# New engine orders in a kernel of one transformer layer, with three pairs' mean squares taken by VectorE's statistics

### Which function is being tuned?

```python
x = x + layernorm(attention_block(layernorm(x)))
x = x + layernorm(feed_forward(layernorm(x)))

# attention_block, for each token, 16 heads of 8 components:
xn = rms(x, g1); Q, K, V = xn @ Wq.T, xn @ Wk.T, xn @ Wv.T
kv1 = einsum('bshe,bshd->bsed', elu(K)[first half], V) * SCALE     # the same with the second half: kv2
w1 = einsum('bshe,bsed->bshd', elu(Q)[first half], kv1)            # the same with the second half: w2
attn = (1 - LAMBDA_INIT) * rms(w1 - lmb * w2, g2)
attn = rms(attn, g3) + attn
out = gelu(attn @ W1.T) @ W2.T + attn

# feed_forward, hidden width 512, weights of -1, 0 and 1:
h = silu(x @ w1.T * s1) * (x @ w2.T * s2)
h = gelu(h @ h1.T * sh1); h = gelu(h @ h2.T * sh2)
return h @ w3.T * s3
```

### What does the change do?

- GpSimd takes the products of keys and values of tiles 1, 3 and 7 in place of 1, 3 and 5, and the second products of tiles 3 and 7 in place of 3, 5 and 7; VectorE takes the others.
- The mean square of the attention block's result of pairs 0, 1 and 3 is taken by VectorE, with `bn_stats` and `bn_aggr` straight from the bank, where ScalarE took it with `Square` and an accumulator for all four pairs. Pair 2 stays on ScalarE. `rstd("attn")` then adds only the epsilon for these pairs.
- TensorE transposes the first pair ahead of `spread_rows`, which spreads the row of constants over the partitions, and the second pair ahead of the first pair's query and key matmuls.
- VectorE takes the statistics of all four pairs of the input before it scales the first.
- All the orders (TensorE, ScalarE, VectorE, GpSimd) and the banks are new; idle matmuls are 28 calls where they were 37. Two semaphores of the last normalisation are made one.

```diff
-    KV_PRODUCTS_ON_POOL = (1, 3, 5)
-    W_PRODUCTS_ON_POOL = (3, 5, 7)
+    KV_PRODUCTS_ON_POOL = (1, 3, 7)
+    W_PRODUCTS_ON_POOL = (3, 7)
+    BLOCK_STATS_ON_DVE = (0, 1, 3)
...
     IDLE_MATMULS = {
-        ("rows", 0): 14, ("x_t", 0): 4, ("qk", 0): 2, ("x_t", 2): 3, ("token", 3): 10, ("f1", 0, 0): 4,
+        ("x_t", 0): 12, ("token", 2): 10, ("xn2_t", 0): 2, ("f1", 0, 0): 4,
     }
...
             def rstd(name, p):
-                pool.wait_ge(stats_ready[name], p + 1)
+                if name == "attn" and p in BLOCK_STATS_ON_DVE:
+                    pool.wait_ge(block_stats_ready, BLOCK_STATS_ON_DVE.index(p) + 1)
+                elif name == "attn":
+                    pool.wait_ge(stats_ready[name], len([q for q in range(p + 1) if q not in BLOCK_STATS_ON_DVE]))
+                else:
+                    pool.wait_ge(stats_ready[name], p + 1)
                 eps = LN_EPS * EPS / (1.0 + EPS) if name == "in" else LN_EPS
-                if name in ln_ss:
+                if name == "attn" and p in BLOCK_STATS_ON_DVE:
+                    nc.gpsimd.tensor_scalar(ln_arg[name][:, pair(p)], block_stats[:, pair(p), 1], eps, None, ALU.add
+                                            ).then_inc(arg_ready[name], 1)
...
             constants(); masks(); scales(); rstd("in", 0); reorder("v"); rstd("in", 1); rstd("in", 2)
-            rstd("in", 3); kv_products(1); scale_w3(); kv_products(3); centre_w23(); kv_products(5); w_products(3)
-            w_products(5); token_gain(0); w_products(7); rstd("attn", 0); rstd("attn", 1); rstd("mid", 0)
-            rstd("mid", 1); tokens(2); low("gate", 0, 0); rstd("attn", 2); rstd("attn", 3); low("gate", 0, 3)
-            rstd("mid", 2); rstd("mid", 3); low("h1", 0, 1); rstd("ffn", 0); rstd("ffn", 1); low("h1", 2, 1)
-            low("gate", 3, 2); rstd("ffn", 2)
+            rstd("in", 3); scale_w3(); kv_products(1); kv_products(3); centre_w23(); w_products(3); kv_products(7)
+            token_gain(0); tokens(0); w_products(7); rstd("attn", 0); rstd("attn", 1); token_squares(2)
+            rstd("mid", 0); rstd("mid", 1); token_gain(2); low("gate", 0, 0); rstd("attn", 2); low("gate", 0, 1)
+            low("gate", 0, 2); low("gate", 0, 3); rstd("mid", 2); normalise_mid(2); low("gate", 1, 1)
+            rstd("attn", 3); low("h1", 0, 2); low("h1", 0, 3); low("h1", 0, 0); rstd("mid", 3); normalise_mid(3)
+            low("h1", 1, 1); low("gate", 3, 0); low("h1", 2, 0); rstd("ffn", 0); rstd("ffn", 1); rstd("ffn", 2)
...
-            load_table(EXP_AND_LN); reorder("q"); reorder("k"); copy_rows(); copy_x_t(0); lambda_exp(); relu(0)
-            v_copy(1); exp(0); copy_x_t(1); rests(0); v_copy(3); relu(1); exp(1); relu(2); rests(1); v_copy(5)
-            exp(2); copy_x_t(3); rests(2); relu(3); exp(3); kv_copy(3); squares(0); head_ln(0); head_exp(0)
-            squares(1); token_squares(0); copy_kv_t(2); head_ln(1); token_ln(0); head_exp(1); kv_copy(5)
-            token_exp(0); token_squares(1); copy_kv_t(3); token_ln(1); token_exp(1); load_table(GELU_AND_TANH); kv_copy(7)
-            squares(2); mlp_gelu(0); mlp_gelu(1); load_table(EXP_AND_LN); block_squares(0); head_ln(2); head_exp(2)
-            squares(3); token_squares(2); block_squares(1); head_ln(3); mid_squares(0); head_exp(3); token_ln(2)
...
+            load_table(EXP_AND_LN); reorder("q"); reorder("k"); copy_x_t(0); copy_rows(); lambda_exp(); relu(0)
+            v_copy(1); exp(0); copy_x_t(2); relu(1); v_copy(3); exp(1); copy_x_t(3); rests(0); relu(2); relu(3)
+            exp(2); exp(3); copy_kv_t(0); rests(1); copy_kv_t(1); rests(2); kv_copy(3); v_copy(7); squares(0)
+            copy_kv_t(2); head_ln(0); head_exp(0); token_squares(0); squares(1); token_ln(0); head_ln(1)
+            token_exp(0); head_exp(1); copy_kv_t(3); token_squares(1); kv_copy(7); squares(2); token_ln(1)
+            token_exp(1); load_table(GELU_AND_TANH); mlp_gelu(0); squares(3); mlp_gelu(1); load_table(EXP_AND_LN); head_ln(2)
+            head_ln(3); head_exp(2); head_exp(3); mid_squares(0); token_squares(3); mid_squares(1); token_ln(2)
+            token_ln(3); token_exp(2); token_exp(3); load_table(GELU_AND_TANH); tanh(0, 0); mlp_gelu(2); tanh(0, 1)
+            tanh(0, 2); tanh(0, 3); xn2_high(1); block_squares(2); mlp_gelu(3); high("gate", 0, 1)
...
+            def block_squares(p):
+
+                dve.wait_ge(block_ps, p + 1)
+                for t in tiles(p):
+                    last = nc.vector.bn_stats(block_parts[:, t, :], tile_of(bank("block", p), t))
+                last.then_inc(parts_ready, 1)
+
+                dve.wait_ge(parts_ready, PAIRS + BLOCK_STATS_ON_DVE.index(p) + 1)
+                for t in tiles(p):
+                    last = nc.vector.bn_aggr(block_stats[:, t, :], block_parts[:, t, :])
+                last.then_inc(block_stats_ready, 1)
+
...
-            stats_in(0); stats_in(1); scale_in(0); stats_in(2); stats_in(3); lambda_products(); scale_in(1)
-            lambda_fold(); scale_in(2); elu(0); copy_x_t(2); kv_products(0); scale_in(3); elu(1); kv_products(2)
-            copy_kv_t(0); w23_sums(); elu(2); w_products(0); copy_kv_t(1); w_products(1); kv_products(4)
-            w_products(2); elu(3); gain_columns(); kv_products(6); heads(0); kv_products(7); heads(1)
-            w_products(4); flag(); token_gain(1); tokens(0); tokens(1); w_products(6); heads(2); block_residual(0)
-            block_residual(1); heads(3); token_squares(3); normalise_mid(0); token_gain(2); xn2_high(0); xn2_low(0)
-            token_gain(3); normalise_mid(1); tokens(3); silu(0, 0); silu(0, 1); gate(0, 0); silu(0, 2); gate(0, 1)
...
+            stats_in(0); stats_in(1); stats_in(2); stats_in(3); scale_in(0); scale_in(1); scale_in(2); copy_x_t(1)
+            lambda_products(); gain_columns(); scale_in(3); lambda_fold(); elu(0); kv_products(0); elu(1)
+            w23_sums(); kv_products(2); elu(2); elu(3); kv_products(4); w_products(0); w_products(1)
+            kv_products(5); w_products(2); flag(); kv_products(6); heads(0); w_products(4); w_products(5); heads(1)
+            w_products(6); token_gain(1); tokens(1); block_squares(0); block_squares(1); block_residual(0)
+            heads(2); heads(3); block_residual(1); normalise_mid(0); xn2_high(0); xn2_low(0); token_gain(3)
+            tokens(2); tokens(3); normalise_mid(1); silu(0, 0); gate(0, 0); silu(0, 1); high("gate", 0, 0)
...
-            spread_rows(); transpose_x(0); qk(0); v(0); transpose_x(1); transpose_x(2); v(1); qk(1); qk(2)
-            kv_transposes(0); kv_transposes(1); transpose_x(3); v(2); kv_transposes(2); kv_fold(0)
-            kv_transposes(3); qk(3); v(3); kv_fold(1); w_transposes(0); w_transposes(1); kv_transposes(4)
-            head_sums(0); w_transposes(2); w_transposes(3); kv_transposes(5); head_sums(1); token_sums(0)
-            kv_fold(2); kv_transposes(6); kv_transposes(7); token_sums(1); total_rests(); w_transposes(4)
-            kv_fold(3); w_transposes(5); mlp_up(0); mlp_up(1); head_sums(2); mlp_down(0); w_transposes(6)
-            w_transposes(7); mlp_down(1); head_sums(3)
+            transpose_x(0); spread_rows(); transpose_x(1); qk(0); v(0); transpose_x(2); qk(1); v(1); transpose_x(3)
+            v(2); qk(2); qk(3); kv_transposes(0); kv_transposes(1); kv_transposes(2); kv_fold(0); kv_transposes(3)
+            v(3); kv_transposes(4); kv_fold(1); w_transposes(0); w_transposes(1); total_rests(); kv_transposes(5)
+            head_sums(0); w_transposes(2); w_transposes(3); kv_transposes(6); kv_fold(2); token_sums(0)
+            head_sums(1); kv_transposes(7); w_transposes(4); kv_fold(3); w_transposes(5); token_sums(1); mlp_up(0)
+            head_sums(2); w_transposes(6); w_transposes(7); mlp_up(1); mlp_down(0); head_sums(3); mlp_down(1)
...
             def with_ffn(exact):
-                token_sums(2); token_sums(3); transpose_xn2(0); up("f1", 0, 0, exact); up("f1", 0, 1, exact)
-                up("f1", 0, 2, exact); up("f2", 0, 0, exact); up("f2", 0, 1, exact); up("f2", 0, 2, exact)
-                up("f1", 0, 3, exact); mlp_up(2); transpose_xn2(1); mlp_up(3); up("f2", 0, 3, exact); mlp_down(2)
...
+                token_sums(2); token_sums(3); transpose_xn2(0); up("f1", 0, 0, exact); up("f2", 0, 0, exact)
+                up("f2", 0, 1, exact); mlp_up(2); up("f1", 0, 1, exact); up("f1", 0, 2, exact)
+                up("f1", 0, 3, exact); transpose_xn2(1); mlp_down(2); up("f2", 0, 2, exact); up("f2", 0, 3, exact)
+                mlp_up(3); hidden("h1", 0, 0, 0, 1, exact); up("f2", 1, 0, exact); up("f1", 1, 0, exact)
```

More of the change, by code:

```diff
@@ L39, in layer_program @@
     BANK_USES = [
[L40 to L43, removed]
[6 rows of a table removed]
[L50 to L53, removed]
[5 rows of a table removed]
+        [("x_t", 0), ("x_t", 3), ("kv_t", 1), ("head", 0), ("attn", 2), ("f2", 0, 1), ("f1", 1, 1), ("f2", 1, 1),
+         ("h1", 1, 0), ("f1", 2, 3), ("y", 0), ("h2", 2, 0), ("h2", 3, 3)],
```

(99 more changed lines are left out.)

69 lines of the change are left out of this document (2 added, 67 removed), and 23 rows, old and new, of the table BANK_USES.

### What did one profiled run look like?

One profiled execution on the slowest core, in us unless ns is written; L12 is line 12 of the kernel. 1 busy time (PEld: TensorE's weight loads), 2 busy tenths in 40 slices (PEclk: granted clock), 3 DMA queues, 4 the chain that ended last, 5 costly groups with the idle time before them and its releaser, 6 DMA issues.

```text
span 97.4 us, 2053 instructions; the slowest of 8 cores (96.7 to 97.4 us)
## 1 busy us (share of the span) xinstructions
PE 90.3 (93%) x714; PEld 86.5 (89%) x714; DVE 61.9 (64%) x166; ACT 65.5 (67%) x181; POOL 37.7 (39%) x67
## 2 busy tenths in 40 slices
PE   3999899699999999899999999999999999999940
PEld 3997789699999899698899999999999999999930
DVE  0339469999994550398889986406899659380040
ACT  0421498985368899979998995826666863573970
POOL 6858339789503664463079430000005431200030
PEclk9999999999999999999999999999999999999998
DMA  1889999992000000000000000000000110000003
GB/s 43 247 176 226 253 334 389 437 417 98 0 3 3 7 3 0 0 0 0 0 7 0 0 0 7 0 0 0 0 0 0 60 55 0 7 0 7 0 7 108
DMA packets 4030, 7.05 MB, mean 72 GB/s; under 512 B 433, under 2 KB 2482, under 8 KB 3762
## 3 DMA queue, kind: packets, MB, share of 16 engines
q1 hardware_dynamic: 3442, 6.56, 20.5%
q10 hardware_dynamic: 576, 0.34, 1.2%
HBM read 3.75 MB, written 0.52 MB: 44 GB/s over the span
## 4 chain that ended last, share of the span: by engine, by line
PE 81%; DVE 7%; ACT 4%; issue 3%; POOLq 1%; POOL 1%; DVEq 0%; ACTq 0%
PE ps L1018 15%; PE ps L1020 15%; PE ps L885 13%; PE ps L873 10%; PE ps L999 8%; PE ps L1033 4%; DVE prods L321 2%; PE ps L945 2%; PE ps L901 2%; PE ps L969 2%; PE ps L980 2%; PE ps L979 2%; PE ps L939 2%; PE ps L926 2%; ACT L517 1%
## 5 line engine op out<-in xcount | busy, mean ns | idle before, releaser
L658 ACT ACTIVATE h_act<-ps,columns_sb 128x256 f32<-128x256 f32 x32 | 14.0, 474 | 8.2 <-PE ps L1020 8.1
L885 PE MATMUL ps<-ident,prods 128*128 128x128 f32 x128 | 15.6, 274 | 0.8 <-DVE prods L321 0.8
L1018 PE MATMUL ps<-h_act_hi,h_hi 128*128 128x256 f32 x64 | 16.0, 285 | 0.0
L1018 PE MATMUL ps<-gate_act_hi,h_hi 128*128 128x256 f32 x64 | 15.7, 282 | 0.0
L1020 PE MATMUL ps<-h_act_lo,h_hi 128*128 128x256 f32 x64 | 15.6, 280 | 0.0
L1020 PE MATMUL ps<-gate_act_lo,h_hi 128*128 128x256 f32 x64 | 15.5, 279 | 0.0
L885 PEld LDWEIGHTS ps<-ident,prods 128*128 128x128 f32 x128 | 14.3, 143 | 1.2 <-issue 1.0
L873 PE MATMUL ps<-ident 128*128 128x128 f32 x74 | 12.4, 334 | 1.6 <-POOL ident L418 1.6
L873 PEld LDWEIGHTS ps<-ident 128*128 128x128 f32 x74 | 11.7, 244 | 2.0 <-POOL ident L418 1.6
L1018 PEld LDWEIGHTS ps<-h_act_hi,h_hi 128*128 128x128 f32 x64 | 12.0, 188 | 0.1
L1020 PEld LDWEIGHTS ps<-gate_act_lo,h_hi 128*128 128x128 f32 x64 | 12.1, 188 | 0.0
(11 more groups left out here) (126 smaller groups left out, 197.7 us busy)
## 6 DMA issues: line engine op xcount, KB each, us to landing
h_full<-in_h_t SPq DMA_DIRECT2D x2, 1024.0 KB, 12.7
h_hi<-h_full SPq DMA_DIRECT2D x2, 1024.0 KB, 6.3
f_full<-in_f_t SPq DMA_DIRECT2D x1, 512.0 KB, 8.2
f_hi<-f_full SPq DMA_DIRECT2D x1, 512.0 KB, 7.8
out<-x SPq DMA_DIRECT2D x3, 128.0 KB, 1.8
w_sb<-in_w SPq DMA_DIRECT2D x1, 320.0 KB, 6.9
xs<-in_x SPq DMA_DIRECT2D x2, 128.0 KB, 3.8
xs<-in_x ACTq DMA_DIRECT2D x2, 128.0 KB, 5.2
```

The lines of the kernel that those rows point to most:

```text
L658: nc.scalar.activation(act_full[name][:, p % 2, j, :], bank(name, p, j)[:, 0:PTOK], ACT.Gelu, scale=scale[:, j:j + 1]).then_inc(full_ready ...
L885: last = nc.tensor.matmul(to, source[:, b * PT:(b + 1) * PT], ident[:, :], is_transpose=True, start=(b == 0), stop=(b == blocks - 1))
L1018: nc.tensor.matmul(to, w_hi[what][:, w_at], act_hi[source][:, p % 2, k, :], start=(k == 0), stop=False)
```

### What were the times without the change?

| | before |
|---|---|
| time, median of 3 runs | 98.92 us (98.78 to 98.99) |
| time of the profiled execution | 99.15 us |
| its span, slowest core | 97.4 us |
| spans of the 8 cores | 96.7 to 97.4 us |
| TensorE matmul (PE) busy | 90.3 us, 93% |
| ScalarE (ACT) busy | 65.5 us, 67% |
| VectorE (DVE) busy | 61.9 us, 64% |
| GpSimd (POOL) busy | 37.7 us, 39% |
| share of the chain that ended last | PE 81%, DVE 7%, ACT 4%, issue 3% |

### Did it help?

The edit cost 2.6% of the run time.

The changed kernel took 101.56 us (median of 4 runs, 101.07 to 102.0) where the kernel before took 98.95 us (98.78 to 99.12). The ratio is 1.0259, 95% interval 1.0232 to 1.0286: slower by 2.6 us.

The account below looks back on a forecast made before the run. TensorE was taken to bound the kernel, so only an earlier start of the feed-forward matmuls could win. The sum was 98.92 - 1.0 (front) + 0.9 (longer chain) = 98.8 us, range 97.8 to 99.9 us.

Parts of the forecast that it names:

- the strongest way to end slower: Before the first transposes: over 2 us idle, TensorE at the slower pace until about 12 us, 99.8 us; any slowdown over 0.2%: 0.40.
- The step that failed: At the first transposes, near 9.4 us: the 98.8 us forecast let TensorE work on without the slower pace; no size given.
- The front gains 1.0 us by an earlier second pair: Front: pair 1's copy moves from 12.90 to about 11 us, giving about 1.0 us by the end of the block's matmuls.
- The chain through two layer norms grows by 0.9 us: Pair 0's chain behind the block's matmuls, 5.3 us long: new orders on TensorE, VectorE and GpSimd lengthen it by about 0.9 us.
- The feed-forward part moves by no more than 0.2 us: Feed-forward matmuls from 44.96 us: same work almost without a gap, so no more than 0.2 us either way.
- The first pair's transposes stay near 9.4 us.: Front: the first scaling comes later, behind the last statistics, but the row's spreading leaves its path; transposes stay near 9.4 us.
- the likeliest case: Whole kernel: front gain nearly all given back by the longer chain, no slower pace of TensorE counted, 98.8 us.
- Its price for the lower clock: Front: TensorE at the pace of the first idle passes until about 12 us, front gains nothing, 99.8 us against 98.8 us.

### Why was the prediction wrong?

The main cause: the new start leaves TensorE idle for 2.5 to 2.7 us before its first real work on the slowest cores, the granted clock falls to half, and these cores run from 10 to 16 us at 0.50. On those cores everything from the first transposes on takes 90.1 to 90.2 us, and 87.6 to 87.7 us on the cores of the same execution that kept the clock: 2.5 us. The slowest core of the kernel before began its transposes as late (9.49 us, and 9.37 us now) and took 87.9 us from there on. So at full clock the change wins 0.3 us, the half clock takes 2.5 us, and the span grew by 2.2 us, from 97.4 to 99.6 us (2.6 us between the medians of the times). With ten more idle matmuls in that gap, and nothing else changed, the kernel went from 2.6% slower to 1.0% slower. With only the new order of VectorE's statistics, the transposes ahead of the spreading of the row and the twelve idle matmuls put into the kernel before, five of its cores were idle for 3.2 to 4.0 us and it became 3.5% slower. With the whole old start put back into the changed kernel, 0.3% was left.

The prediction was 98.8 us: 1.0 us won in the front, 0.9 us given back in a longer chain, nothing in the feed-forward part. It named the gap in TensorE's work before the first transposes as the strongest way to end slower, at 99.8 us. The step that failed is the one that let TensorE begin its real work at full clock. Point by point, at full clock first (core 0 of the changed kernel against core 0 of the kernel before):

- The front gains 1.0 us by an earlier second pair. Right, at full clock: from the first transposes to the last of the block's matmuls it was 39.23 - 9.49 = 29.7 us and is 36.30 - 7.47 = 28.8 us, and the copy of the second pair's transposes began 1.5 us behind the first transposes (8.98 us) where it had been 3.4 us (12.90 us).
- The chain through two layer norms grows by 0.9 us. Right in sign, wrong in size. From the end of the last block matmul to the first feed-forward matmul it was 44.96 - 39.62 = 5.3 us and is 42.23 - 36.69 = 5.5 us. VectorE's statistics of pair 0 did end the wait for ScalarE's table load: they began 0.04 us behind that pair's matmuls, where ScalarE's squares had begun 0.40 us behind. Counted from pair 0's own block matmuls, whose end moved from 36.98 to 35.36 us, the chain even became shorter, from 8.0 to 6.9 us. It looks longer from the last block matmul, because that one, of pair 1, now ends 1.3 us behind pair 0's and not 2.6 us. What each detour cost was not measured.
- The feed-forward part moves by no more than 0.2 us. Missed: from its first matmul to the end it was 52.44 us and is 52.87 us, 0.4 us more. TensorE waits 0.18 us of it at 63.45 us for VectorE's low part of the activations; the rest was not traced.
- These three make -0.9 + 0.2 + 0.4 = -0.3 us, where the prediction had -0.1 us. So the sum for a full clock was nearly met, but by luck, with two terms off in opposite directions.
- "The first pair's transposes stay near 9.4 us." Met on the two slowest cores (9.37 and 9.40 us), but this is where the failing step sat: the likeliest case took TensorE to work at its full clock from there on. The prediction saw that the idle matmuls would end near 7 us and that a gap of over 2 us would follow, on the same rows, and still made full clock the likeliest case. Its price for the lower clock was too low as well: 1.0 us (99.8 for 98.8 us), with the lower pace ending at about 12 us. Measured, the granted clock of the slowest core was 0.50 from 10 to 16 us and 0.82 as a mean from 16 to 18 us, and that cost 2.5 us.
- What the prediction did not have at all is that the eight cores differ. It read one core, whose loads had come at one moment. In one execution of the changed kernel the first transposes began between 7.47 and 9.40 us, and the spans lie between 95.1 and 99.6 us. Three cores ended 1.6 to 2.3 us ahead of the slowest core of the kernel before, and none of it counts, since the slowest core sets the time.

The second cost is the missing slack. In the kernel before, the first pair waits for the load of pair 1 only, and the spreading of the row with 18 idle matmuls stands ahead of it. On one of its cores pair 1 came at 7.70 us and its transposes still began at 9.01 us; its eight spans lay within 0.7 us. In the changed kernel the first pair waits for all four loads, the second pair's transposes stand ahead of the first queries, and whatever a load is late by is passed on. With the gap filled and VectorE's order put back, one execution had every core at 95.7 to 97.0 us and yet the median was 0.8% above the kernel before, through single cores at 98 us. That these were cores with late loads was not seen, as those executions have no trace; that putting the whole start back brought the 0.8% down to 0.3% was measured.

On the half clock the Trainium skill, "TensorE: Matmul & The Clock Gate", Part 1, says that the array's clock has two levels, 2.4 GHz and half of it, 1.2 GHz, set by how busy the engine has lately been. The trace agrees: from 10 to 16 us the granted clock was 1.00 on the core that had been idle for 0.41 us and 0.50 on the one that had been idle for 2.53 us. The same page, in "HAM oscillation — how this bites in real kernels", tells of a kernel in which each wait for a transfer sent the next stretch of matmuls off at half rate. The trace agrees here too: 2.53 us of waiting that began with a load of x, and from 10 us on 6 us at 0.50.

### What carries over to other kernels?

Idle matmuls at the start are a bridge to the first real work, and in this kernel the bridge had to reach the latest moment at which the data comes on any core, not the moment seen on one core of one trace. When an edit moves a wait onto a load, look at that load on all cores before trusting a saved microsecond, and count the idle time of TensorE ahead of the work as a risk to the clock behind it. Where spans of cores differ by more than in the kernel before, subtract the start of the first real work from each: what is left tells a late start from a slow clock.
